# The written order of all 742 steps of an attention kernel, in place of tick tables that give every batch one pattern

## The chip, the cores and the metric

The kernel runs on one core of one Trainium2 chip. The metric is device time in microseconds (us) of one launch, from inputs in device memory to the output there. Five engines have a queue of instructions each and run it in order: PE (TensorE, matmuls and transposes), DVE (VectorE), ACT (ScalarE), POOL (GpSimd) and SP (SyncE, which here issues nearly all DMAs). They meet only at semaphores.

## The reference

The input x is 4 batches x 256 tokens x 512. Cut to what matters:

```python
xn = layernorm(x)
qkv = xn @ qkv_w + qkv_b                     # 512 -> 3*512, 32 heads of 16
q, k = rope(q), rope(k)
probs = softmax(q @ k.T / 4 + causal mask)   # 256 x 256 per head
s = (probs @ v) @ out_w + out_b
logits = xn @ router_w.T                     # 4 experts, the best 2 kept
gates = softmax(best two of logits)
delta = sum_e gates[e] * (xn @ A[e].T) @ B[e].T * 4
out = x + s * silu(delta)
```

## The kernel before, in words

A batch is two tiles of 128 tokens. Everything is written by hand for the five queues. One list, ORDER, names the steps of the whole launch; each engine's program walks through this same list and emits, for each step, the instructions (and waits) that it has in that step. So the list sets the order in each of the five queues, and nothing else sets it. The kinds of step, with b the batch, t the token tile, and what each engine does:

- weights i (8 of them), experts, bias: ACT makes a rounded upper part of a weight piece (L482), DVE (the first four) or POOL (L427, the other four) the lower part. The products of the projections are made in three passes of such parts.
- ln_stats, ln_apply, xt: DVE statistics, POOL root, DVE normalising into xn (L621), PE transposes xn (L790), ACT and DVE make x_hi (L489) and x_lo (L626).
- proj b.t.c.k: PE, a quarter k (of 4) of the product for column group c. c = 0 is q, c = 1 is k (512 columns, three matmuls, L763 to L765, and a bias matmul L770 with the last quarter), c = 2 and 3 are v with the expert columns (288 and 292 columns). After the last quarter, q and k are rotated: DVE twice (L638, L640), POOL adds (L432). v goes through DVE alone (L659).
- qkt b.t.w: PE transposes the rotated q or k (L806); ACT, DVE twice (L673, L676) and POOL (L441) split it into three bf16 parts in the tile parts.
- stack b.u: SP issues six DMAs (L371) that lay the parts of four heads (unit u, of 8 per batch) over one another in the tile stack. SP first waits until all four qkt of the batch are done (parts_ready) and, from the second batch on, until the scores of the same unit of the batch before have been made (t_full).
- seed, row, rmax n (96 of each, three per unit): ACT writes the mask into a PSUM bank (L528), PE adds scores (L821), DVE takes the row maxima (L686). There are two such banks, so seed n waits for rmax n-2.
- msplit, mt s (one for each pair of units, 16 in all): POOL splits the maxima, PE transposes them (L830), ACT copies them (L513) and issues a DMA (L518) into stack.
- tt n: PE makes the transposed scores less the maxima (L847, two banks t_bank), ACT the exponential (L540) into one of ten buffers probs, POOL the causal mask (L461).
- pv, ov s: PE multiplies the probabilities of a pair by v (L871, 32 records), ACT copies the result (L551).
- otok, ctxt, wo: transposes back (L880, L887), normalisation (L694, L695), and the output projection (quarters, L763 to L770), then DVE (L755), POOL (L468) and a store by SP (L377).
- gate_a, gate_b, gmt, delta: the routing on DVE with an exponential on ACT, PE (L894, L905, L906), ACT (L575), DVE (L748).

All PE results of xt, proj, qkt, mt, otok, ctxt, gmt, delta and wo share three PSUM banks (misc_bank) that are handed out in the order of the list.

The list comes from plan (which the diff replaces, with its tables). In the kernel before, five tables give each step a tick: ATTENTION one tick for each of four pairs in a batch, ROW one for each other step of a batch, and FIRST, SECOND and LAST replace some of ROW's in batch 0, 1 and 3. The ticks are shifted by 400 a batch and sorted. So batches 1 to 3 repeat one pattern, but for these replacements; the attention steps repeat it in batch 0 as well.

Of the kernel before, what the change touches and what calls it, by code (L numbers as in the profile page):

```python
# [34 lines left out]

ATTENTION = {
    ("seed", 0): (-36, -37, -23, -31), ("rmax", 0): (-25, 9, -17, -16), ("row", 0): (-12, -16, -9, -12),
    ("rmax", 1): (-12, 1, -10, 3), ("seed", 1): (-8, -35, -21, -13), ("row", 1): (0, -5, 0, 1),  # L40
    ("seed", 2): (10, 13, 2, -6), ("seed", 3): (13, 4, 7, 4), ("row", 2): (14, 33, 20, 11),
    ("rmax", 2): (15, 17, 4, 7), ("rmax", 3): (40, 26, 32, 35), ("seed", 4): (41, 46, 30, 37),
    ("seed", 5): (45, 48, 54, 47), ("row", 3): (46, 39, 30, 24), ("rmax", 4): (63, 50, 51, 52),
    ("rmax", 5): (65, 54, 55, 56), ("row", 4): (66, 52, 44, 56), ("row", 5): (66, 56, 72, 66),
# [6 lines left out]
ROW = {
    ("ln_stats", 0): -495, ("ln_apply", 0): -440, ("ln_stats", 1): -431, ("xt", 0): -406, ("ln_apply", 1): -400,
    ("xt", 1): -383, ("proj", 0, 0): (-375, 9), ("proj", 1, 0): (-343, 4), ("proj", 1, 1): (-315, 3),
    ("proj", 0, 1): (-306, 7), ("qkt", 1, 0): -264, ("proj", 0, 2): (-257, 0), ("stack", 1): -241, ("stack", 0): -223,
    ("proj", 0, 3): (-219, 1), ("qkt", 1, 1): -205, ("stack", 3): -205, ("qkt", 0, 0): -189, ("stack", 2): -183,
    ("qkt", 0, 1): -161, ("stack", 5): -120, ("proj", 1, 3): (-58, 0), ("proj", 1, 2): (-42, 7), ("stack", 4): -40,
    ("stack", 6): 140, ("stack", 7): 148, ("gate_a",): 297, ("gate_b",): 342, ("gmt",): 419, ("otok", 0, 0): 473,
    ("delta", 0): 525, ("otok", 1, 0): 547, ("ctxt", 0, 0): 561, ("otok", 0, 1): 576, ("ctxt", 0, 1): 627,  # L60
    ("otok", 1, 1): 634, ("delta", 1): 656, ("wo", 0): (669, 12), ("ctxt", 1, 0): 712, ("ctxt", 1, 1): 744,
    ("wo", 1): (795, 4),
}

FIRST = {
    ("bias",): -1875, ("ln_stats", 1): -1229, ("ln_stats", 0): -1195, ("ln_apply", 1): -1184, ("weights", 0): -1182,
    ("xt", 0): -1180, ("ln_apply", 0): -1177, ("stack", 1): -1134, ("weights", 1): -1115, ("weights", 2): -1101,
    ("weights", 3): -1079, ("xt", 1): -1054, ("weights", 4): -1050, ("proj", 0, 0): (-1018, 15),
    ("weights", 5): -1015, ("proj", 1, 0): (-913, 39), ("proj", 0, 1): (-869, 11), ("stack", 0): -847,
    ("proj", 1, 1): (-804, 8), ("qkt", 0, 0): -717, ("qkt", 0, 1): -716, ("qkt", 1, 0): -715, ("qkt", 1, 1): -715,  # L70
    ("proj", 1, 2): (-712, 1), ("stack", 7): -668, ("stack", 2): -626, ("proj", 0, 3): (-621, 8), ("stack", 3): -559,
    ("weights", 6): -451, ("stack", 4): -361, ("proj", 0, 2): (-361, 8), ("stack", 6): -310,
    ("proj", 1, 3): (-217, 0), ("weights", 7): -163, ("stack", 5): -128, ("experts",): 379,
}

SECOND = {
    ("ln_stats", 0): -1378, ("ln_stats", 1): -1343, ("ln_apply", 1): -1274, ("xt", 0): -824,
    ("proj", 0, 1): (-583, 17), ("proj", 0, 0): (-579, 17), ("ln_apply", 0): -534, ("xt", 1): -482,
    ("proj", 0, 2): (-466, 6), ("proj", 1, 0): (-412, 39), ("proj", 1, 2): (-358, 15), ("proj", 1, 1): (-276, 19),
    ("qkt", 0, 1): -178, ("qkt", 1, 1): -175, ("qkt", 0, 0): -166, ("qkt", 1, 0): -164, ("proj", 0, 3): (-149, 13),  # L80
    ("proj", 1, 3): (-84, 29),
}

LAST = {
    ("gate_a",): 113, ("gate_b",): 313, ("gmt",): 463, ("delta", 1): 491, ("delta", 0): 499, ("otok", 0, 0): 504,
    ("otok", 0, 1): 695, ("ctxt", 0, 0): 875, ("otok", 1, 0): 875, ("ctxt", 1, 0): 955, ("ctxt", 0, 1): 1041,
    ("otok", 1, 1): 1370, ("wo", 0): (1408, 1421, 1438, 1458), ("ctxt", 1, 1): 1556,
    ("wo", 1): (1646, 1673, 1791, 1808),
}


def plan(NB, NU):

    NG = NU // 2
    at = {}  # L100
    for s in range(NB * NG):
        for name, tick in ATTENTION.items():
            kind, i = name[0], name[1:]
            if kind in ("seed", "row", "rmax", "tt"):
                step = (kind, 6 * s + i[0])
            else:
                step = (kind, s)
            at[step] = 100 * s + (tick[s % NG] if isinstance(tick, tuple) else tick)
    for b in range(NB):
        ticks = dict(ROW)  # L110
        if b == 0:
            ticks.update(FIRST)
        if b == 1:
            ticks.update(SECOND)
        if b == NB - 1:
            ticks.update(LAST)
        for name, tick in ticks.items():
            step = name[:1] + (b,) + name[1:]
            if name[0] in ("proj", "wo"):
                parts = tick if len(tick) == 4 else [tick[0] + tick[1] * k for k in range(4)]  # L120
                for k in range(4):
                    at[step + (k,)] = 100 * NG * b + parts[k]
            else:
                at[step] = 100 * NG * b + tick
    order = sorted(at, key=at.get)
    for kind in ("weights", "ln_stats", "ln_apply", "xt", "seed", "row", "rmax", "msplit", "mt", "mrow", "tt", "pv", "ov",
                 "gate_a", "gate_b", "gmt", "delta"):
        in_turn = iter(sorted(step for step in order if step[0] == kind))
        order = [next(in_turn) if step[0] == kind else step for step in order]
# [821 lines left out]
```

## Time and profile before

| | |
|---|---|
| three runs | 250.29, 251.03 and 253.16 us, median 251.03 |
| the profiled execution | 252.79 us, of which its span (first to last instruction) 251.0 us |
| busy in the span | PE 220.1 us, DVE 172.5, ACT 147.7, POOL 128.3 |
| mean granted TensorE clock | 0.97 |

The profiled execution is 1.8 us longer than its span and 0.7% longer than the median. A busy time is the time in which at least one instruction of the engine ran; the page also gives the time per group of instructions, the waits, and a chain of work followed back from the end. Granted clock 1.00 is 2.4 GHz, 0.5 is 1.2 GHz. Times below are in us from the start of the span.

### The profile page before, as it was taken

To read this page: it belongs to the slowest core of one execution; us is meant where nothing else is said; L and a number is where in the kernel's file an instruction comes from. 1 tells how busy PE (TensorE), PEld (TensorE's weight loads), DVE (VectorE), ACT (ScalarE), POOL (GpSimd) and SP (SyncE) were. 2 spreads that over 40 slices of the span, in tenths; PEclk is the share of its full clock that TensorE was granted. 3 is DMA by queue.
4 is the path that set the end of the run, shared out by engine and by line. 5 is a ranking of instruction groups with operands and counts; after the bars stand their busy time and mean duration, and the time that the engine had idled before them with its cause. 6 is when DMAs were issued, how large, how long until landed. Compare 5 with 4: busy or idle time off the path is not lost.

```text
span 251.0 us, 5362 instructions
## 1 busy us (share of the span) xinstructions
PE 220.1 (88%) x1792; PEld 164.4 (65%) x1792; DVE 172.5 (69%) x362; ACT 147.7 (59%) x294; POOL 128.3 (51%) x239
## 2 busy tenths in 40 slices
PE   7779699869686889999999999999999879978992
PEld 7657587645464567888668778786596446645671
DVE  6677953765498975668999656689985785851451
ACT  2560331548465974367978543589795898764420
POOL 7258873426275544636666445564664451654212
PEclk9999999999977999999999999999999999979798
DMA  7895015555403545530035455400345555011002
GB/s 241 280 406 198 3 29 104 100 100 102 75 4 63 102 85 103 95 67 4 2 71 101 86 133 124 85 3 2 68 89 96 124 134 95 2 46 44 3 0 84
DMA packets 15672, 22.29 MB, mean 89 GB/s; under 512 B 5150, under 2 KB 5150, under 8 KB 15646
## 3 DMA queue, kind: packets, MB, share of 16 engines
...
## 4 chain that ended last, share of the span: by engine, by line
PE 45%; DVE 15%; SPq 13%; ACT 8%; issue 7%; POOL 7%; DMA 4%; POOLq 1%; ACTq 0%; DVEq 0%
SPq L371 12%; PE o_bank L871 8%; PE misc_bank L763 7%; PE misc_bank L764 6%; PE misc_bank L765 6%; PE t_bank L847 5%; PE row_bank L821 5%; DVE mx L686 4%; ACT probs L540 4%; ACT row_bank L528 2%; DVE part_rest L673 2%; POOL w_lo L427 2%; DMA stack<-in_w_all 2%; DVE parts L676 2%; PE misc_bank L880 2%
## 5 line engine op out<-in xcount | busy, mean ns | idle before, releaser
L686 DVE TENSOR_REDUCE mx<-row_bank 128x2 f32<-128x512 f32 (+1 forms) x96 | 64.4, 685 | 24.6 <-PE row_bank L821 24.2
L528 ACT ACTIVATE row_bank<-row_seed 128x512 f32<-128x512 bf16 x96 | 57.0, 607 | 25.5 <-DVE mx L686 25.2
L461 POOL TENSOR_SCALAR_AFFINE_SELECT probs<-probs 128x256 f32<-128x256 f32 (+1 forms) x96 | 45.1, 487 | 34.6 <-ACT probs L540 33.4
L540 ACT ACTIVATE probs<-t_bank 128x512 f32<-128x512 f32 x96 | 53.8, 602 | 1.4 <-PE t_bank L847 1.0
L763 PE MATMUL misc_bank<-w_hi,x_hi 128*128 128x512 f32 (+2 forms) x128 | 48.0, 375 | 3.6 <-issue 1.6
L821 PE MATMUL row_bank<-stack 96*128 96x128 bf16 (+1 forms) x256 | 36.8, 248 | 12.1 <-ACT row_bank L528 8.9
L764 PE MATMUL misc_bank<-w_lo,x_hi 128*128 128x512 f32 (+2 forms) x128 | 44.4, 347 | 0.0
L765 PE MATMUL misc_bank<-w_hi,x_lo 128*128 128x512 f32 (+2 forms) x128 | 44.4, 347 | 0.0
L847 PE MATMUL t_bank<-stack 99*128 99x256 bf16 (+1 forms) x256 | 33.9, 249 | 3.0 <-ACT probs L540 1.1
L821 PEld LDWEIGHTS row_bank<-stack 96*128 96x128 bf16 x256 | 16.7, 98 | 26.4 <-issue 22.3
L763 PEld LDWEIGHTS misc_bank<-w_hi,x_hi 128*128 128x128 f32 x128 | 24.2, 189 | 7.7 <-DVE rope_sin_part L640 2.1
L432 POOL TENSOR_TENSOR qk_rot<-qk_rot,rope_sin_part 128x512 f32<-128x512 f32 x16 | 20.4, 1282 | 15.1 <-DVE rope_sin_part L640 15.1
L441 POOL TENSOR_TENSOR parts<-part_rest,parts 128x512 bf16<-128x512 f32 x16 | 18.6, 1160 | 18.1 <-DVE parts L676 18.1
L847 PEld LDWEIGHTS t_bank<-stack 99*128 99x128 bf16 x256 | 18.9, 99 | 11.7 <-issue 9.2
L871 PE MATMUL o_bank<-probs,v_ones 128*17 128x128 f32 (+1 forms) x512 | 25.6, 344 | 0.9 <-POOL probs L461 0.8
L765 PEld LDWEIGHTS misc_bank<-w_hi,x_lo 128*128 128x128 f32 x128 | 24.2, 189 | 2.8
L764 PEld LDWEIGHTS misc_bank<-w_lo,x_hi 128*128 128x128 f32 x128 | 24.3, 190 | 1.9
L468 POOL TENSOR_TENSOR fin<-fin,xs 128x512 f32<-128x512 f32 x8 | 10.2, 1273 | 24.7 <-DVE fin L755 24.7
L871 PEld LDWEIGHTS o_bank<-probs,v_ones 128*17 128x17 f32 x512 | 13.8, 101 | 12.7 <-issue 3.7
L638 DVE TENSOR_TENSOR qk_rot<-misc_bank,rope_t 128x512 f32<-128x512 f32 x16 | 11.0, 687 | 13.4 <-PE misc_bank L770 13.2
L498 ACT ACTIVATE parts<-misc_bank 128x512 bf16<-128x512 f32 x16 | 9.3, 601 | 14.1 <-PE misc_bank L806 11.6
L551 ACT ACTIVATE o_t<-o_bank 128x512 f32<-128x512 f32 x16 | 9.5, 594 | 13.0 <-PE o_bank L871 13.0
(105 smaller groups left out, 339.2 us busy)
## 6 DMA issues: line engine op xcount, KB each, us to landing
stack<-parts SPq DMA_DIRECT2D x192, 64.0 KB, 2.3
...
```

Of the source, the lines that this page charges most:

```text
L371: sp.dma_start(stack[D * slot:D * (slot + 1), :, 4 * u:4 * u + 4, :], parts[D * u:D * (u + 1), qp:4 + kp:3 + kp - qp, :, :]).then_inc(stac ...
L432: pool.tensor_tensor(qk_rot[:, t, w, :], qk_rot[:, t, w, :], rope_sin_part[:, r % 2, :], ALU.add).then_inc(rope_done, 1)
L461: pool.affine_select(out=own, in_=own, compare_op=ALU.is_ge, fill=0.0, base=0, pattern=[[0, heads], [1, P]], channel_multiplier=-1).then_i ...
L528: nc.scalar.activation(row_bank[n % 2][:, :], row_seed[:, 0 if n % 3 == 0 else 1, :], ACT.Copy).then_inc(row_seeded, 1)
L540: nc.scalar.activation(probs[:, n % NPR, :], t_bank[n % 2][:, :], ACT.Exp, scale=SCALE).then_inc(exp_done, 1)
L686: dve.tensor_reduce(m[:, h0:h1, t], row_bank[n_ % 2][:, :].rearrange("p (h n) -> p h n", h=h1 - h0), AX.X, ALU.max).then_inc(row_max, 1)
L763: pe.matmul(bank, hi, rhs_hi, start=(k == 0), stop=False)
L764: pe.matmul(bank, hi, rhs_lo, start=False, stop=False)
L765: last = pe.matmul(bank, lo, rhs_hi, start=False, stop=(k == KC - 1 and bias_of is None))
L821: last = pe.matmul(bank[:, j, :], stack[0:96, 0, 4 * u + h, t * P:(t + 1) * P], stack[0:96, 1, 4 * u + h, 0:width], start=False, stop=True ...
L847: last = pe.matmul(bank[:, j, :], stack[0:99, 1, 4 * u + h, kb * P:(kb + 1) * P], stack[0:99, 0, 4 * u + h, q0:S], start=(j == 0), stop=Tr ...
L871: last = pe.matmul(o_bank[32 * h:32 * h + D + 1, j * S + kb * P:(j + 1) * S], v_ones[:, b % 2, kb, 8 * h + 2 * g + j, :], probs[:, n % NPR ...
```

## The change

The tick tables are deleted. A string, TURNS, writes the list out: a word for each step, or for several of the same kind with `*`. Steps of most kinds are taken in turn, so their word is the kind alone; stack, proj, qkt, otok, ctxt and wo carry their indices, and the quarters of a proj or wo that follow one another stand in one word (proj.0.1.1.012). All 742 steps are those of before. The functions that emit instructions aren't touched: each engine has the same instructions with the same rules for their waits. What moves is their order, in every queue, and with it the misc_bank that a step gets.

```diff
-ATTENTION = {
-    ("seed", 0): (-36, -37, -23, -31), ("rmax", 0): (-25, 9, -17, -16), ("row", 0): (-12, -16, -9, -12),
...
-FIRST = {
-    ("bias",): -1875, ("ln_stats", 1): -1229, ("ln_stats", 0): -1195, ("ln_apply", 1): -1184, ("weights", 0): -1182,
...
+TURNS = """
+bias ln_stats*2 ln_apply*2 weights xt weights xt seed weights*3 proj.0.0.0.0123 proj.0.0.1.0123 proj.0.1.1.012
+weights proj.0.1.1.3 qkt.0.0.0 experts proj.0.1.0.0123 qkt.0.0.1 qkt.0.1.1 proj.0.0.3.012 qkt.0.1.0
+proj.0.1.2.01 proj.0.0.3.3 ln_stats*2 stack.0.0 stack.0.1 proj.0.1.2.23 proj.0.0.2.0 proj.0.1.3.01 proj.0.0.2.1
+ln_apply*2 proj.0.0.2.23 xt proj.0.1.3.23 xt proj.1.0.1.0 weights stack.0.2 proj.1.0.1.12 gate_a row
+proj.1.1.1.0 seed row rmax*2 proj.1.0.1.3 proj.1.1.1.12 seed row rmax weights seed row seed rmax proj.1.1.1.3
+proj.1.1.3.0 seed row rmax proj.1.1.3.1 gate_b row rmax proj.1.1.3.23 proj.1.0.0.01 msplit seed*2 row rmax seed
+proj.1.0.0.23 proj.1.1.0.0 mt row*2 rmax*2 seed*2 proj.1.1.0.1 ln_stats proj.1.1.2.0123 stack.0.3 row rmax row
+tt seed proj.1.1.0.2 ln_stats tt*2 row rmax*2 msplit proj.1.1.0.3 seed*2 tt stack.0.4 row rmax row tt*2 seed
+rmax seed gmt proj.1.0.2.01 mt proj.1.0.2.2 row ln_apply*2 proj.1.0.3.0 rmax stack.0.5 seed row rmax seed
+proj.1.0.2.3 proj.1.0.3.123 xt row*2 rmax*2 msplit tt*2 xt stack.0.7 qkt.1.1.1 qkt.1.0.1 seed*2 pv ov qkt.1.0.0
+qkt.1.1.0 tt*2 proj.2.1.0.0 stack.0.6 proj.2.1.0.1 mt row*2 rmax tt*2 seed rmax seed proj.2.1.0.23 proj.2.1.1.0
...
+row tt rmax row seed rmax otok.2.0.0 otok.2.0.1 stack.3.6 seed tt*2 row*2 wo.1.1.01 ov rmax*2 seed*2 tt msplit
+row rmax tt row rmax ctxt.1.1.1 seed*2 pv ov mt row tt wo.1.1.2 gate_a row stack.3.7 rmax*2 seed*2 wo.1.1.3 tt
+row tt rmax seed row rmax msplit seed gmt otok.2.1.0 otok.2.1.1 tt*2 row*2 rmax ctxt.2.0.0 ctxt.2.0.1 tt*2 seed
+pv rmax seed mt tt row rmax seed tt row rmax delta wo.2.0.012 seed tt*2 row rmax row rmax msplit ov wo.2.0.3
+ctxt.2.1.0 gate_b tt ctxt.2.1.1 tt pv mt tt ov tt delta wo.2.1.012 tt*2 wo.2.1.3 tt gmt tt pv tt*2 otok.3.0.0 ov
+delta*2 otok.3.0.1 pv ov ctxt.3.0.0 otok.3.1.0 ctxt.3.1.0 otok.3.1.1 ctxt.3.0.1 wo.3.0.01 ctxt.3.1.1 wo.3.0.23
+wo.3.1.0123
+"""
 def plan(NB, NU):
...
+    in_turn = {kind: iter(args) for kind, args in kinds.items()}
+    order = []
+    for word in TURNS.split():
+        word, _, times = word.partition("*")
+        kind, *args = word.split(".")
+        if kind in in_turn:
+            order += [(kind,) + next(in_turn[kind]) for _ in range(int(times or 1))]
+        elif kind in ("proj", "wo"):
+            order += [(kind,) + tuple(int(i) for i in args[:-1]) + (int(k),) for k in args[-1]]
+        else:
+            order.append((kind,) + tuple(int(i) for i in args))
     return order
```

The list of before, for the same part of the launch, puts stack 0.1 ahead of 0.0, and then 0.7, 0.2, 0.3, 0.4, 0.6 and 0.5; its first row stands after 24 of the quarters of q and k and 20 of v, and both weights 4 and 5 stand ahead of the first rotation (after proj.0.0.0.3).

## Rows read from the trace of the kernel before

**Rows 1.** Busy time of each engine in four stretches; PEclk is the granted clock.

```profile
8.00:90.00 82.00, 65.19 (x439) 48.77 (x437) 58.57 (x105) 41.18 (x76) 44.94 (x62) 0.96 0.48 119
90.00:191.00 101.00, 99.34 (x876) 76.91 (x876) 76.94 (x169) 68.39 (x144) 53.45 (x103) 1.00 0.37 70
191.00:235.00 44.00, 38.33 (x369) 24.49 (x368) 26.38 (x61) 33.75 (x70) 20.94 (x49) 0.93 0.32 72
235.00:251.00 16.00, 10.81 (x79) 7.76 (x78) 5.99 (x15) 2.02 (x5) 2.55 (x2) 0.93 0.08 33
```

**Rows 2.** Timeline of PE: start, us, what, [idle before <- what ended it].

```profile
45.60 0.40 PE L821 MATMUL row_bank<-stack 96*128 96x128 bf16 x4
...
67.99 0.40 PE L821 MATMUL row_bank<-stack 96*128 96x128 bf16 x4 [1.79 <-DMA stack<-parts]
...
90.00 1.49 PE L871 MATMUL o_bank<-probs,v_ones 128*17 128x256 f32 x32 [0.56 <-POOL probs L461]
...
191.08 1.50 PE L871 MATMUL o_bank<-probs,v_ones 128*17 128x256 f32 x32
...
235.03 1.95 PE L871 MATMUL o_bank<-probs,v_ones 128*17 128x256 f32 x32
```

**Rows 3.** The chain that ended last, in order of time: start, us, what.

```profile
33.39 1.18 POOL parts L441
34.59 0.68 SPq L371
...
65.64 2.30 DMA stack<-parts
```

**Rows 4.** What SP waited for, and SP's issues of line 371 (ns min/median/max).

```profile
SPq L371 <- POOL parts L441: 43.3, 4, 11.9
L371 SPq DMA_DIRECT2D stack<-parts x192: 585/594/1900, 34.6 to 211.5; - x192
```

**Rows 5.** Timeline of POOL, the first 25 us.

```profile
15.36 5.40 POOL L427 TENSOR_TENSOR w_lo<-stack,w_hi 128x1160 fp32r<-128x1160 f32 x2 [7.51 <-ACT w_hi L482]
21.57 1.29 POOL L432 TENSOR_TENSOR qk_rot<-qk_rot,rope_sin_part 128x512 f32<-128x512 f32 x1
```

**Rows 6.** Timeline of PE in the steady stretch: the distance between starts is the pace.

```profile
93.47 0.40 PE L763 MATMUL misc_bank<-w_hi,x_hi 128*128 128x512 f32 x1
93.70 0.40 PE L764 MATMUL misc_bank<-w_lo,x_hi 128*128 128x512 f32 x1
...
111.37 0.29 PE L764 MATMUL misc_bank<-w_lo,x_hi 128*128 128x288 f32 x1
111.50 0.29 PE L765 MATMUL misc_bank<-w_hi,x_lo 128*128 128x288 f32 x1
...
112.44 0.60 PE L880 MATMUL misc_bank<-ident,o_t 128*128 128x128 f32 x4
112.87 0.61 PE L847 MATMUL t_bank<-stack 99*128 99x128 bf16 x6
113.32 0.60 PE L821 MATMUL row_bank<-stack 96*128 96x256 bf16 x4
```

**Rows 7.** The page, part 5: count | busy, mean ns | idle before, releaser.

```profile
L686 DVE TENSOR_REDUCE mx<-row_bank 128x2 f32<-128x512 f32 (+1 forms) x96 | 64.4, 685 | 24.6 <-PE row_bank L821 24.2
L528 ACT ACTIVATE row_bank<-row_seed 128x512 f32<-128x512 bf16 x96 | 57.0, 607 | 25.5 <-DVE mx L686 25.2
L540 ACT ACTIVATE probs<-t_bank 128x512 f32<-128x512 f32 x96 | 53.8, 602 | 1.4 <-PE t_bank L847 1.0
```

**Rows 8.** Two DVE lines one by one: count, duration ns min/median/max.

```profile
L676 DVE CAST parts<-part_rest x16: 426/428/1040, 27.7 to 175.2; 128x512 bf16<-128x512 f32 x16
L621 DVE TENSOR_SCALAR xn<-xs,ln_mv,ln_rs x8: 537/540/1507, 6.9 to 140.7; 128x512 f32<-128x512 f32 x8
```

**Rows 9.** Timeline of PE: its first transpose and its last matmul.

```profile
7.90 0.60 PE L790 MATMUL misc_bank<-ident,xn 128*128 128x128 f32 x4
...
246.09 0.40 PE L770 MATMUL misc_bank<-bias_rows,pick_rows 128*128 128x512 f32 x1
```

More of the change, by code:

```diff
@@ L53 @@
[L53 to L63, printed above, removed]
@@ L65 @@
-FIRST = {
-    ("bias",): -1875, ("ln_stats", 1): -1229, ("ln_stats", 0): -1195, ("ln_apply", 1): -1184, ("weights", 0): -1182,
[L67 to L89, printed above, removed]
@@ L92, in plan @@
-def plan(NB, NU):
[L99 to L129, printed above, removed]
@@ new lines @@
+rmax*2 pv seed*2 row rmax proj.2.0.3.3 row rmax seed ov seed msplit stack.1.4 proj.2.0.1.3 ctxt.0.0.0 row rmax
+tt*2 proj.2.1.2.01 seed ln_apply proj.2.1.2.23 otok.0.1.0 tt otok.0.1.1 mt row rmax row rmax tt seed stack.1.6
+delta*2 seed proj.2.1.3.0123 tt stack.1.5 row rmax ctxt.0.0.1 tt seed row rmax stack.1.7 qkt.2.0.0 seed
+proj.2.0.2.0123 tt qkt.2.1.0 tt row rmax qkt.2.1.1 row qkt.2.0.1 stack.2.0 rmax msplit tt*2 wo.0.0.0123 seed row
+ln_apply rmax xt gate_b seed*2 pv xt row rmax tt*2 row rmax mt proj.3.0.1.0123 seed row rmax seed ctxt.0.1.0 row
@@ new lines @@
+rmax stack.2.2 msplit tt*2 stack.2.1 ov proj.3.0.0.01 seed proj.3.0.0.2 seed proj.3.0.0.3 tt ctxt.0.1.1 row*2
+rmax*2 mt tt pv ov tt stack.2.4 tt stack.2.3 wo.0.1.0 seed wo.0.1.12 seed row tt row stack.2.5 rmax*2 gmt seed
+wo.0.1.3 seed tt*2 row*2 rmax seed rmax pv msplit seed stack.2.6 row rmax tt row rmax seed*2 tt proj.3.1.1.01
+row mt gate_a rmax row seed rmax tt proj.3.1.1.23 proj.3.1.0.0 row rmax seed row tt proj.3.1.0.1 rmax
+proj.3.1.0.2 stack.2.7 seed msplit seed tt*2 row rmax row rmax proj.3.1.0.3 ov proj.3.0.2.01 seed*2 mt row tt
@@ new lines @@
+rmax row seed rmax seed gate_b pv ov tt proj.3.0.2.23 row rmax tt row rmax msplit qkt.3.0.0 qkt.3.0.1 qkt.3.1.0
+pv seed*2 qkt.3.1.1 tt*2 stack.3.0 proj.3.1.2.01 row rmax mt row tt*2 proj.3.1.2.2 proj.3.1.3.0 rmax
+proj.3.1.3.1 seed*2 proj.3.1.3.2 proj.3.1.2.3 proj.3.1.3.3 row tt row tt rmax*2 otok.1.1.0 seed*2 otok.1.0.0
+otok.1.0.1 ov tt row rmax tt row stack.3.1 rmax msplit delta*2 seed*2 stack.3.2 proj.3.0.3.0123 tt*2 stack.3.3
+row*2 rmax ctxt.1.0.0 mt pv rmax seed*2 stack.3.4 otok.1.1.1 ctxt.1.0.1 row tt rmax tt stack.3.5 row rmax seed*2
@@ new lines @@
+ctxt.2.1.0 gate_b tt ctxt.2.1.1 tt pv mt tt ov tt delta wo.2.1.012 tt*2 wo.2.1.3 tt gmt tt pv tt*2 otok.3.0.0 ov
+delta*2 otok.3.0.1 pv ov ctxt.3.0.0 otok.3.1.0 ctxt.3.1.0 otok.3.1.1 ctxt.3.0.1 wo.3.0.01 ctxt.3.1.1 wo.3.0.23
+wo.3.1.0123
+"""
+def plan(NB, NU):
+    kinds = {
+        "weights": [(0, i) for i in range(8)], "bias": [(0,)], "experts": [(0,)],
+    }
+    for kind in ("ln_stats", "ln_apply", "xt", "delta"):
+        kinds[kind] = [(b, t) for b in range(NB) for t in range(2)]
+    for kind in ("seed", "row", "rmax", "tt"):
+        kinds[kind] = [(n,) for n in range(3 * NB * NU)]
+    for kind in ("msplit", "mt", "pv", "ov"):
+        kinds[kind] = [(s,) for s in range(NB * NU // 2)]
+    for kind in ("gate_a", "gate_b", "gmt"):
+        kinds[kind] = [(b,) for b in range(NB)]
+    in_turn = {kind: iter(args) for kind, args in kinds.items()}
[9 more added lines that the diff above has]
+            order.append((kind,) + tuple(int(i) for i in args))
```

11 lines of the change are left out of this document (5 added, 6 removed), and 4 rows, old and new, of the table ATTENTION.

## The prediction, made before the changed kernel was run

> **What bounds the kernel now.** I read the stages first [rows 1]. From 90 to 191 us PE is busy 99.34 of 101.00 us at the full clock: there PE itself is the bound. From 8 to 90 it is busy only 65.19 of 82 us, and from 191 to 235 38.33 of 44, both with part of the time at 1.2 GHz (clock 0.96 and 0.93). So the question for a change of order is how much of these two ends it can bring to the state of the middle.
>
> How much work is there? Between the pv of 90.00 and that of 191.08 us [rows 2] the old list has exactly two batches' worth of steps, less one xt. PE was busy 99.3 us for them; so a batch is some 49.7 us of PE, and four are 199 us. PE starts at 7.90 and its last matmul ends at 246.49 [rows 9]: 238.6 us for 199 of work. Some 40 us are lost, and by the pv of 90.00 I count (below, by the same prices) 58 of work done in 82 us, so 24 of the loss lie in front and nearly all the rest behind 191.
>
> Why in front? The chain of work [rows 3] shows it: the last split of q and k of batch 0 ends at 34.57, and from 34.59 on SP issues the 48 stack DMAs of that batch without a pause until 65.6; the last lands at 67.9. In PE's timeline [rows 2] a row of unit 5, whose DMAs come last in the old list, starts at 67.99 after waiting for that landing. 31.05 us for 48 issues is 0.65 each, 3.9 a unit, and a landing takes 2.3 more. Unit 0, wanted first, is issued second: its row starts at 45.60. While SP goes through the units out of the order in which they are used, PE consumes the projections of batch 1 and then has nothing else.
>
> **The change, part by part.** No instruction is added or removed. The edits are moves.
>
> *Prices on PE* are distances between starts in the steady stretch [rows 6]: 0.23 us for a matmul of 512 columns, 0.13 for one of 288, 0.43 to 0.44 for four transposes, 0.22 for a row or tt step (two tt steps from 112.87 to 113.32). So a quarter of q or k is 0.70, with the bias 0.93, a quarter of v 0.40; a pv takes 1.4 to 1.5 [rows 2].
>
> *Batch 0 up to the first row.* The new list has 19 quarters of q and k (13.3, and 0.9 for four biases), 16 of v (6.4), four xt and four qkt (3.5) ahead of row 0: 24.1 us on PE, from 7.90 to 32.0 with no wait. What decides is when unit 0 lands. POOL's queue comes first: before, both w_lo passes (5.40 us from 15.36) stand ahead of the first rotation, which starts at 21.57 [rows 5]. Now only one pass does and the second comes after two rotations. Without waits POOL's work after 15.36 is 5.40 + 4 x 1.29 + 4 x 1.18 = 15.3 us, so all four splits end at 30.6 instead of 34.57; the DVE instructions that feed them are spread likewise. Bounds: 30.6 and the old 34.57; I take 30.6, since PE has each qkt's input ready earlier than POOL can take it. Unit 0 is now issued first: 30.6 + 3.9 + 2.3 = 36.8 for row 0, against 45.60. PE waits 4.8 us there.
>
> *Rows of batch 0.* The units land at 36.8 and every 3.9 us after that, in the order 0 to 5, 7, 6. Adding up PE's steps between, I find unit 2 wanted at 45.9 (landing 44.6), unit 5 at 59 (56.3), unit 6 at 68 (64.1): the swap of 6 and 7 costs nothing, for unit 6 is the later one and still in time. ACT, though, waits for all eight units before the first qkt of batch 1; that comes up at some 63.5, and the last unit is there at 64.1.
>
> *To the first row of batch 1.* From row 0 to row 24 stand 24 quarters of q and k with six biases (18.2), 16 of v (6.4), 23 rows and 16 tt (8.6), two xt and four qkt (2.6), a pv and small ones (1.9): 37.7 us. SP's second round starts once the four splits of batch 1 are done. From 64.1 there follow a copy on ACT (0.6, as L528 [rows 7]), on DVE four times a subtraction (0.69, as L686) and a cast (0.43 to 1.04 [rows 8]), and POOL's 1.18: 70.4 to 72.8. I take 71.7. Unit 0 of batch 1 lands at 71.7 + 6.2 = 77.9; PE would be there at 36.8 + 37.7 = 74.5. So row 24 is at 77.9, 3.4 us lost; it was near 86.6 before, with 8 us of later projections still to do. SP's wait for such splits was 43.3 us in four waits [rows 4], so its queue has room.
>
> *The middle.* After row 24 there remain 199 - 24.1 - 37.7 = 137.2 us of PE work. In the steady stretch PE idled 1.7 of 101 us [rows 1]; until the tenth pv the new list has 83 us, which by that rate is 1.4 of waiting. I take twice that, 2.8, because each batch has its own pattern now; bounds 0 and 6. One sign for the low side comes from the lists: a row can be issued only after the row two before it has gone through DVE's maximum and ACT's seed, 0.69 + 0.61 us [rows 7]. Fifteen of the 94 such distances are shorter than that plus the hand-overs in the old list on PE, one in the new.
>
> *The last pairs.* There ACT comes near to PE. Between the tenth and the fourteenth pv the new list has 31.3 us of PE work and, at 0.54 a step when back to back, 33 of ACT (22 seeds, 24 exponentials, copies, small DMAs). The old list is worse off, with no projections left: ACT 33.75 busy of 44 from 191 on, PE 38.33 [rows 1]. For the new list the loss is at least the 2 us by which ACT exceeds PE; if PE keeps only the old busy share, 0.87, it is 6.2 on 42 us. I take 5, nearer to the row.
>
> *The tail.* From the last pv at 235.03 [rows 2] to the end of PE at 246.49 PE has 10.2 us of work, so 1.3 of waiting, and 4.5 us follow for the last addition and store up to 251.0. The new list has the same chain in nearly the same order; I take 1.0 and 4.5.
>
> *The sum.* 77.9 + 137.2 + 2.8 + 5 + 1.0 + 4.5 = 228.4 us of span. The profiled execution took 252.79 for a span of 251.0, so 1.8 on top: 230.2; and the median of the runs is 0.993 of the profiled one: 228.5 us.
>
> *A cost that the sum leaves out.* The cast L676 takes 0.43 us alone and up to 1.04, the normalisation L621 0.54 and up to 1.51 [rows 8], the long ones while POOL is at work. A tighter list gives more such meetings: at the longest, all 16 and all eight, 9.8 + 7.8 us of DVE time, of which some part is there already; DVE isn't the bound in most stages, so I add nothing and leave 4 us in the range. The Trainium skill (SBUF — State Buffer, "Who interferes with whom") says that VectorE in a two-port mode and GpSimd lock each other out for a whole instruction. By that rule a cast behind a 1.18 us POOL instruction would take up to 1.6 us; the rows show at most 1.04, so the full price isn't seen here, and the sum would rise by at most those same few us where DVE is awaited.
>
> **The rivals.** *ACT-bound end.* The last six pairs gain nothing: PE does there as it did in the old end, where by my prices 31.8 us of work took the 44 us from pv 191.08 to pv 235.03. The new end has 42 of PE work, so 58 us, 16 lost where I put 5: 239.5. For it speaks ACT at 33.75 of 44; against it that the old end has only 6.4 us of PE work a pair (five pairs) for 6.8 of busy ACT, the new 7.0, so PE has something to do while ACT catches up.
>
> *Front given back.* What PE gains until row 24 is work of batch 2 done early; if the later batches stay paced by the splits and SP's 31 us a batch, PE waits at each first row and ends as before: 249 to 253. Against: 31 of SP stands against 49.7 of PE a batch.
>
> *Slower: uncovered hand-overs.* The row, maximum, seed loop costs PE 1.3 us each time it isn't covered. If ACT and DVE get to their steps late, because in their queues seeds and maxima now stand behind other steps that wait on PE, it would happen at rows whose PE distance looks long. From some 19 uncovered rows of 94 beyond my sum it is as slow as before; with 25 it is 260. For it: ACT already waits 25.5 us in all for maxima [rows 7]. Against it: the count of short distances above.
>
> *Nothing late.* Row 24 isn't late, ACT's tie costs nothing: 228.5 less 3.4, 5 and half the middle is 219.
>
> **How the numbers follow.** The forecast has 0.65, the ACT-bound end 0.15, front given back 0.07, slower 0.05, nothing late 0.08. The range of 218 to 242 takes in the forecast with its bounds, the better case and the ACT-bound end. A change within 1% (2.5 us) is about what a measurement of this kernel can't tell from none. Faster by more: 0.65 + 0.15 + 0.08 = 0.88; same 0.07; slower 0.05.
>
> **What would show it.** SP's first issue of line 371 near 31 us, the first row near 36.8, the row of batch 1's unit 0 near 78; PE idle in front by 10 us and not 24; in the last pairs ACT busy above 0.85 of the time; a PE busy share near 0.94. If SP's first issue stays at 34.6, the POOL step is wrong and some 4 us are missing. The prediction is wrong if PE waits for seeds throughout, or if DVE, with 172.5 us of work, becomes what PE waits for between the fourth and ninth pv, which I checked by queue sums alone.

## The result, and the profile after

The changed kernel takes 235.05 us (median of four runs, 232.65 to 235.76) against 252.09 for the kernel before in the same comparison: the ratio is 0.9329, with a 95% interval of 0.9219 to 0.944. The forecast was 228.5, in a range of 218 to 242. The profiled execution took 234.48 us for a span of 232.7. Ratios, here and below, leave out executions more than 1.5% above the fastest of the same kernel, so they can differ by some tenths of a per cent from the quotient of the medians beside them.

The stages of the changed kernel, as in [rows 1]; the third ends at its last pv, where that of [rows 1] ended too.

```profile
8.00:90.00 82.00, 73.53 (x521) 56.99 (x522) 70.59 (x129) 46.24 (x85) 48.70 (x67) 0.98 0.49 119
90.00:191.00 101.00, 95.97 (x936) 74.50 (x928) 80.39 (x171) 77.77 (x160) 56.28 (x116) 1.00 0.44 85
191.00:217.00 26.00, 23.37 (x237) 16.81 (x234) 16.29 (x35) 19.27 (x41) 14.81 (x32) 1.00 0.26 63
217.00:233.00 16.00, 10.52 (x79) 7.69 (x78) 6.14 (x14) 3.15 (x8) 2.92 (x3) 0.98 0.09 34
```

In front PE idles 8.5 us of 82 instead of 16.8. The middle, though, idles 5.0 of 101 where it idled 1.7. The 44 us from 191 to the last pv have become 26. PE's busy time fell too, from 220.1 to 209.8 us for the same instructions. Part of that would be the clock's: with the two levels of the grant, a mean of 0.970 over 251.0 us is some 15 us at 1.2 GHz, and 0.992 over 232.7 us some 4 (both estimates, from the means alone). Line numbers are lower by 27 than before: L821 (row) is L794, L371 (stack issues) L344, L441 (last part of a split) L414, L676 (cast) L649.

PE's timeline at the steps that the forecast names, as in [rows 2]: rows 0, 1, 24, 27, 90 and 93, and the last pv.

```profile
39.81 0.40 PE L794 MATMUL row_bank<-stack 96*128 96x128 bf16 x4
42.98 0.38 PE L794 MATMUL row_bank<-stack 96*128 96x256 bf16 x2 [2.02 <-ACT row_bank L501]
...
83.31 0.40 PE L794 MATMUL row_bank<-stack 96*128 96x128 bf16 x4 [0.18 <-DMA stack<-parts]
87.07 0.40 PE L794 MATMUL row_bank<-stack 96*128 96x128 bf16 x4 [0.90 <-DMA stack<-parts]
...
195.90 0.61 PE L794 MATMUL row_bank<-stack 96*128 96x128 bf16 x6 [1.12 <-DMA stack<-parts]
200.05 0.40 PE L794 MATMUL row_bank<-stack 96*128 96x128 bf16 x4 [0.40 <-DMA stack<-parts]
...
217.59 1.50 PE L844 MATMUL o_bank<-probs,v_ones 128*17 128x256 f32 x32
```

Rows 24, 27, 90 and 93 are the first uses of units 0 and 1 of batch 1 and of units 6 and 7 of batch 3, and each waits for its stack. That sends the reader to SP. Its stack issues, taken batch by batch (count, duration ns min/median/max, start of the first and of the last issue), first of the kernel before, then of the changed one:

```profile
L371 SPq DMA_DIRECT2D stack<-parts x48: 585/594/1257, 34.6 to 65.6; - x48
L371 SPq DMA_DIRECT2D stack<-parts x48: 585/593/1858, 76.3 to 109.2; - x48
L371 SPq DMA_DIRECT2D stack<-parts x48: 585/594/1900, 125.9 to 160.3; - x48
L371 SPq DMA_DIRECT2D stack<-parts x48: 585/594/1429, 176.9 to 211.5; - x48
```

```profile
L344 SPq DMA_DIRECT2D stack<-parts x48: 591/593/1606, 33.5 to 64.7; - x48
L344 SPq DMA_DIRECT2D stack<-parts x48: 585/593/1467, 76.5 to 109.7; - x48
L344 SPq DMA_DIRECT2D stack<-parts x48: 585/594/1566, 120.0 to 153.0; - x48
L344 SPq DMA_DIRECT2D stack<-parts x48: 585/594/1742, 163.3 to 197.6; - x48
```

Each batch is a round of 48 issues that lasts 31 to 35 us in both kernels (I name a round by its batch, 0 to 3). Between a round's last issue and the next round's first stand the landing, the four splits of the next batch, and nothing else that SP does. These gaps, from issue to issue, were 10.7, 16.7 and 16.6 us; now they are 11.8, 10.3 and 10.3. Round 3 begins 13.6 us earlier. With first issue, rounds, gaps and what follows the last issue (39.5, now 35.1) the span adds up exactly in both kernels: of the 18.3 us between the spans, 12.7 lie in the second and third gap, 4.4 behind the last issue, 1.1 before the first, 0.1 in the rest. This is the time as SP's queue sees it, and by itself not the cause: in the kernel before, the two long gaps (109 to 126 and 160 to 177 us) lie in the stretch in which PE idled 1.7 us of 101. PE waited there for a stack at one row of the whole launch, the one of batch 0 at 67.99 [rows 2]:

```profile
PE row_bank L821 <- DMA stack<-parts: 1.8, 1, 1.8
```

PE's own account is another one. Take from the start of a step the PE work done before it, at the prices of the prediction (an estimate): by this the changed kernel is ahead by some 12 us at pv.2, 11 at pv.10 and 18 at the last pv, so the lead is made in front and behind pv.10, and the middle only keeps it. In front the difference lies between row 0 and row 24, first before, then after (columns as in [rows 1]):

```profile
45.60:86.64 41.04, 31.61 (x256) 21.66 (x255) 29.29 (x61) 25.36 (x51) 18.71 (x38) 0.92 0.42 76
39.81:83.31 43.50, 40.53 (x295) 30.98 (x294) 38.90 (x73) 28.03 (x55) 27.03 (x47) 1.00 0.41 74
```

What fills a gap is seen in POOL's timeline, whose L441 (now L414) ends a split: the first and the last of batch 2's four, before and after.

```profile
113.47 1.17 POOL L441 TENSOR_TENSOR parts<-part_rest,parts 128x512 bf16<-128x512 f32 x1 [1.35 <-DVE parts L676]
...
124.66 1.17 POOL L441 TENSOR_TENSOR parts<-part_rest,parts 128x512 bf16<-128x512 f32 x1 [0.77 <-DVE parts L676]
```

```profile
113.92 1.16 POOL L414 TENSOR_TENSOR parts<-part_rest,parts 128x512 bf16<-128x512 f32 x1 [3.51 <-DVE parts L649]
...
118.81 1.17 POOL L414 TENSOR_TENSOR parts<-part_rest,parts 128x512 bf16<-128x512 f32 x1 [0.36 <-DVE parts L649]
```

The first split comes at the same time in both: ACT's copy for it waits for the last stack of the batch before. The other three follow within 4.9 us instead of 11.2, because the written list has the four qkt steps close together and the tick tables spread them.

### The profile page after: what moved, and what is told of

Its sections match the earlier page's. It is cut to its first block, busy times and chain, and to the rows that moved or that the text cites. A ratio compares the mean times of both kernels' runs of the same rounds, so it can differ in the third digit from the quotient of the medians.

```text
span 232.7 us, 5362 instructions
## 1 busy us (share of the span) xinstructions
PE 209.8 (90%) x1792; PEld 162.4 (70%) x1792; DVE 177.9 (76%) x362; ACT 148.2 (64%) x294; POOL 129.2 (56%) x239
## 4 chain that ended last, share of the span: by engine, by line
PE 39%; SPq 23%; DVE 20%; issue 7%; DMA 5%; ACT 4%; POOL 1%; POOLq 1%; DVEq 0%; ACTq 0%
SPq L344 21%; PE misc_bank L736 8%; PE misc_bank L737 7%; PE misc_bank L738 7%; PE row_bank L794 5%; DVE part_rest L646 4%; PE t_bank L820 4%; DVE mx L659 3%; PE o_bank L844 3%; DMA stack<-in_w_all 2%; DMA stack<-parts 2%; DVE parts L649 2%; PE misc_bank L853 2%; DVE x_lo L599 1%; DMA o_t<-in_bias 1%
## 5 line engine op out<-in xcount | busy, mean ns | idle before, releaser
L659 DVE TENSOR_REDUCE mx<-row_bank 128x2 f32<-128x512 f32 (+1 forms) x96 | 62.8, 683 | 17.2 <-PE row_bank L794 17.2
L501 ACT ACTIVATE row_bank<-row_seed 128x512 f32<-128x512 bf16 x96 | 56.0, 605 | 19.2 <-DVE mx L659 18.1
L434 POOL TENSOR_SCALAR_AFFINE_SELECT probs<-probs 128x256 f32<-128x256 f32 (+1 forms) x96 | 46.4, 498 | 34.7 <-ACT probs L513 33.8
L513 ACT ACTIVATE probs<-t_bank 128x512 f32<-128x512 f32 x96 | 53.8, 599 | 14.7 <-PE t_bank L820 12.7
L736 PE MATMUL misc_bank<-w_hi,x_hi 128*128 128x512 f32 (+2 forms) x128 | 48.6, 379 | 3.7 <-DVE rope_sin_part L613 1.4
L794 PE MATMUL row_bank<-stack 96*128 96x128 bf16 (+1 forms) x256 | 34.3, 246 | 9.0 <-ACT row_bank L501 5.1
L820 PE MATMUL t_bank<-stack 99*128 99x256 bf16 (+1 forms) x256 | 32.6, 246 | 0.0
L794 PEld LDWEIGHTS row_bank<-stack 96*128 96x128 bf16 x256 | 17.0, 97 | 20.6 <-issue 11.4
L844 PE MATMUL o_bank<-probs,v_ones 128*17 128x128 f32 (+1 forms) x512 | 23.9, 327 | 0.0
L414 POOL TENSOR_TENSOR parts<-part_rest,parts 128x512 bf16<-128x512 f32 x16 | 19.0, 1186 | 7.9 <-DVE parts L649 7.9
L844 PEld LDWEIGHTS o_bank<-probs,v_ones 128*17 128x17 f32 x512 | 13.1, 97 | 9.2 <-issue 2.1
L441 POOL TENSOR_TENSOR fin<-fin,xs 128x512 f32<-128x512 f32 x8 | 10.3, 1285 | 13.1 <-DVE fin L728 13.1
L649 DVE CAST parts<-part_rest 128x512 bf16<-128x512 f32 x16 | 14.1, 884 | 0.5
```

The lines of the kernel that those rows point to most:

```text
L434: pool.affine_select(out=own, in_=own, compare_op=ALU.is_ge, fill=0.0, base=0, pattern=[[0, heads], [1, P]], channel_multiplier=-1).then_i ...
L501: nc.scalar.activation(row_bank[n % 2][:, :], row_seed[:, 0 if n % 3 == 0 else 1, :], ACT.Copy).then_inc(row_seeded, 1)
L513: nc.scalar.activation(probs[:, n % NPR, :], t_bank[n % 2][:, :], ACT.Exp, scale=SCALE).then_inc(exp_done, 1)
L659: dve.tensor_reduce(m[:, h0:h1, t], row_bank[n_ % 2][:, :].rearrange("p (h n) -> p h n", h=h1 - h0), AX.X, ALU.max).then_inc(row_max, 1)
L736: pe.matmul(bank, hi, rhs_hi, start=(k == 0), stop=False)
L794: last = pe.matmul(bank[:, j, :], stack[0:96, 0, 4 * u + h, t * P:(t + 1) * P], stack[0:96, 1, 4 * u + h, 0:width], start=False, stop=True ...
```

## The experiments

The first runs are about the missing 6.5 us in front, where the trace shows DVE held up beside POOL. (The runs came in three groups, each on one chip with the kernel before beside it, so ratios of different groups compare kernels across chips.) DVE's timeline in the changed kernel has a cast of batch 0's split and, later, two products of the gate, 128x16 each:

```profile
22.46 2.91 DVE L649 CAST parts<-part_rest 128x512 bf16<-128x512 f32 x1
...
38.96 2.43 DVE L688 TENSOR_TENSOR g_eq<-g_eq,before 128x16 f32<-128x16 f32 x2
```

POOL's timeline at the same times:

```profile
21.12 2.75 POOL L400 TENSOR_TENSOR w_lo<-stack,w_hi 128x1160 fp32r<-128x1160 f32 x1
23.83 1.26 POOL L405 TENSOR_TENSOR qk_rot<-qk_rot,rope_sin_part 128x512 f32<-128x512 f32 x1
...
38.88 2.38 POOL L400 TENSOR_TENSOR wo_lo<-probs,wo_hi 128x1024 fp32r<-128x1024 f32 x1 [3.32 <-ACT wo_hi L455]
```

The cast ends at 25.37, just after the second POOL instruction, and the first product, 2.34 us by itself, ends with the third (the second takes 0.16). ACT pays for the second case, and with it PE at row 1, whose seed stands behind the gate's exponential in ACT's queue:

```profile
42.13 0.21 ACT L541 ACTIVATE g_exp<-g_exp 128x8 f32<-128x8 f32 x1 [3.33 <-DVE g_exp L693]
42.25 1.10 ACT L501 ACTIVATE row_bank<-row_seed 128x512 f32<-128x512 bf16 x2
```

**Four kernels on one chip: the changed one, each collision taken away, both.** The first is the changed kernel itself.

> The changed kernel with nothing altered, as the measure for the three kernels beside it on the same chip. Both theories expect its time of the first comparison, 235.1 us give or take 0.7, and in its trace a weight subtraction on POOL over which one cast of batch 0's split on DVE takes over 2 us, and row.1 about 2 us late behind the gate's exponential on ACT.

235.62 us, ratio to before 0.9283 (0.9249 to 0.9316). Row 1 waited 2.01 us as expected; the longest cast was only 1.53 us this time, so how long that one is held varies from one execution to the next.

```
-   if kind == "weights" and step[2] >= 4:        (POOL)
+   if kind == "weights" and step[2] in (4, 6, 7):
-   if kind == "weights" and step[2] < 4:         (DVE)
+   if kind == "weights" and step[2] in (0, 1, 2, 3, 5):
```

> The lower part of weight tile 5 is made by DVE instead of POOL; the order is the same. Theory A (the front is short by collisions of DVE with POOL's long subtractions, and what is lost there comes back at the end): DVE has 1.7 us free at 18.8, where the subtraction of some 1.3 us goes, the first cast falls from 2.91 to under 1 us, the four splits of batch 0 end near 31 instead of 33.5, row.0 starts near 37.5 instead of 39.8, PE's wait of 1.36 us at 27.2 shrinks, and the time falls by 1.5 to 3 us, to 232 to 233.5. Theory B (PE has enough other work there, and later the second round of stack loads sets row.24): row.0 comes earlier by 2 us and row.24 by under 0.5, and the time stays within 0.7 us of the changed kernel. Against both: the subtraction on DVE delays the rope products behind it by 1.3 us, and the splits come no earlier.

Ratio 0.9187 (0.9145 to 0.9229), 1.0% below the changed kernel, whose interval it doesn't touch; median 233.66. In its profiled execution, of 235.31 us, the longest cast is 1.05 us, SP's first issue comes at 31.4 and row 0 at 37.54, and row 24 at 82.36, where it was 83.31. By the two ratios it gains 2.4 us, by the medians 2.0: theory A.

```
- ... proj.1.0.1.12 gate_a row proj.1.1.1.0 ... proj.1.1.3.1 gate_b row rmax ... msplit seed*2 row ... mt row*2 rmax*2 seed*2 ...
+ ... proj.1.0.1.12 row proj.1.1.1.0 ... proj.1.1.3.1 row rmax ... msplit seed*2 gate_a row ... mt row*2 rmax*2 seed*2 gate_b ...
```

> Both halves of batch 0's gate are moved some 10 us later in the order, the first to behind the first two seeds after msplit.0, the second to behind mt.0; POOL has no long instruction there. Theory A: the two products of the gate that took 2.4 us on DVE take under 0.3, ACT no longer holds seed.1 for 3.3 us, row.1 starts without its wait of 2.0 us, and the time falls by 1 to 2 us, to 233 to 234. Theory B: row.1 comes 2 us earlier and the rows behind it wait longer for the stack loads or for the row maxima; row.24 moves by under 0.5 us and the time stays within 0.7 us of the changed kernel.

Ratio 0.9224 (0.9194 to 0.9253), median 233.88: 0.6% below, the two intervals just overlapping. All eight products take 168 to 176 ns, row 1 starts at 40.68 with no wait, row 24 at 81.60, but row 90 now waits 2.11 us for its stack instead of 1.12. Theory A: 1.5 of the 2.0 us are left at the end.

> Both edits together. Theory A: the two gains add, 3 to 4.5 us, so 230.5 to 232, which is within 4 us of the 228.5 forecast. Theory B: row.0 and row.1 come 2 and 4 us earlier, the rows after them wait for the stack units that SP issues one by one at 0.6 us a transfer, and the time is within 1 us of the changed kernel.

Ratio 0.918 (0.9144 to 0.9215), median 232.29. By the ratio that is no more than the first edit alone. The gains don't add in full: their sum would be 0.9128, just below the interval; the medians, 1.4 us apart, leave open whether the second edit still adds something. Row 24 is at 81.61 (in a profiled execution of 235.52 us), as with the gate's edit alone, and SP's round 1 begins at 75.1 in both.

So the collisions are real and worth about 1% of time. The rest of the gain and of the miss lay elsewhere.

**Parts of the change by themselves.** First the order of batch 0's units, undone in the new list and done alone in the old one.

```
- ... stack.0.0 stack.0.1 ... stack.0.2 ... stack.0.3 ... stack.0.4 ... stack.0.5 ... stack.0.7 ... stack.0.6 ...
+ ... stack.0.1 stack.0.0 ... stack.0.7 ... stack.0.2 ... stack.0.3 ... stack.0.4 ... stack.0.6 ... stack.0.5 ...
```

> The changed kernel, but batch 0's eight stack units are issued in the order of the kernel before (1, 0, 7, 2, 3, 4, 6, 5) at the same eight places. If the unit order carries a good part of the gain in front, row.0 waits one unit longer (some 3.5 us) and row.6 two units longer (some 4 more), the score of the front shifts by 4 to 7 us and the time rises by about as much, to 239 to 242. Rival: other waits in the front cover it (PE has projections of batch 1 to do meanwhile), and it rises by under 1.5 us.

238.19 us, ratio 0.9426 (0.9376 to 0.9477), 1.5% above the changed kernel's 0.9283. Between the two expectations: row 0 waits 3.32 us more, no more is added at row 6, and the 3.3 us stay to the end.

```profile
43.12 0.61 PE L794 MATMUL row_bank<-stack 96*128 96x128 bf16 x4 [3.32 <-DMA stack<-parts]
```

```
  FIRST:
-   ("stack", 1): -1134, ("stack", 0): -847, ("stack", 7): -668, ("stack", 2): -626, ("stack", 3): -559,
-   ("stack", 4): -361, ("stack", 6): -310, ("stack", 5): -128
+   ("stack", 0): -1134, ("stack", 1): -847, ("stack", 2): -668, ("stack", 3): -626, ("stack", 4): -559,
+   ("stack", 5): -361, ("stack", 6): -310, ("stack", 7): -128
```

> The kernel before with one part of the change alone: batch 0's stack units in order of use, 0 to 7. If the unit order is the front's gain by itself, row.0 starts 3.5 us earlier, the waits at rows 6 to 24 shrink, and the time falls by 4 to 6 us, to 246 to 248. Rival: the second round of issues and the half clock of the starved front keep the rest, and the time falls by under 2 us.

253.76 us, ratio 1.0027 (0.999 to 1.0065): nothing. In the old list row 0 is not waiting for its unit at all; it starts at 48.01 without a wait, because PE has other steps ahead of it.

```profile
48.01 0.40 PE L821 MATMUL row_bank<-stack 96*128 96x128 bf16 x4
```

Then hybrids of the two lists: plan() builds both and joins them behind a step.

```
+   first, then = new, old        (the other hybrid: old, new)
+   head = first[:first.index(("pv", 2)) + 1]
+   return head + [step for step in then if step not in head]
```

> The written order up to and with pv.2 (247 of 742 steps), then the remaining steps in the order that the tick tables give. From the offsets of the two profiles (time less the work done on PE, 33.5 us at pv.2 before and 21.6 after) the front is worth 11.9 us if the parts are independent: 239 to 241. Rival: the early front only runs into the old order's waits (the stacks of batch 1, the long waits of the last pairs), and under 8 us remain.

252.06 us, ratio 0.9943 (0.9903 to 0.9983). Up to pv.3 (97.81, against 96.90) PE is nearly as early as in the changed kernel; then it loses 10 us in one place. PE's row 34 and ACT's queue there (lines are higher by 102 than in the changed kernel):

```profile
113.34 1.10 PE L896 MATMUL row_bank<-stack 96*128 96x256 bf16 x4 [10.07 <-ACT row_bank L603]
```

```profile
100.34 1.09 ACT L615 ACTIVATE probs<-t_bank 128x512 f32<-128x512 f32 x2
112.11 0.60 ACT L573 ACTIVATE parts<-misc_bank 128x512 bf16<-128x512 f32 x1 [10.67 <-DMA stack<-parts]
112.60 1.11 ACT L603 ACTIVATE row_bank<-row_seed 128x512 f32<-128x512 bf16 x2
```

ACT's copy for qkt.2.1.0 may overwrite the parts only when batch 1's last stack has landed. SP had begun that round at 77.7 and no earlier than in the kernel before (76.3), though PE was ahead; the old list puts the copy where it is in time for a late PE. The seeds behind it wait, and PE with them. The stages around it (columns as in [rows 1]) show the clock's part: while PE stood idle the grant fell to 1.2 GHz (0.79 in the mean of the first stretch), stayed there for most of the second (0.53) and was full in the third.

```profile
99.80:113.30 13.50, 3.47 (x33) 3.17 (x30) 2.41 (x4) 2.83 (x7) 1.11 (x3) 0.79 0.49 88
113.30:118.00 4.70, 4.66 (x23) 4.07 (x24) 3.62 (x10) 3.97 (x8) 3.74 (x9) 0.53 0.02 5
118.00:125.00 7.00, 6.81 (x81) 4.98 (x80) 5.30 (x11) 4.87 (x12) 2.21 (x3) 1.00 0.01 2
```

> The tick tables' order up to and with pv.2, then the remaining steps in the written order. If the parts are independent this keeps the rest of the gain, 5 to 7 us, so 245 to 247; the two hybrids together then give the whole 17. Rival: the front's delay is covered by nothing and by itself brings the last pairs' half-clock stretches back: under 3 us of gain, 249 to 251.

252.87 us, ratio 1.0018 (0.9974 to 1.0062). At the joint it goes wrong in another way: what the new list has done early, projections of batch 2 above all, is done in one piece, in SP's round 1 unit 6 waits 8.3 us for the tt steps before it, and pv.3 comes at 118.36, 10 us later than before. From there to the last pv it takes 118.7 us where the kernel before takes 127.0: the written rest does keep 8 us, and the joint eats them. Neither half has the gain by itself. The end's part stands all the same, as the stretch from pv.10 to the last pv shows in the kernel before, in the changed one and in this hybrid:

```profile
191.08:235.03 43.95, 38.28 (x369) 24.49 (x369) 26.41 (x61) 33.67 (x69) 20.94 (x49) 0.93 0.32 72
179.00:217.59 38.59, 34.31 (x363) 24.13 (x362) 24.91 (x59) 29.04 (x63) 20.49 (x44) 1.00 0.34 77
198.38:237.01 38.63, 34.26 (x364) 24.14 (x363) 24.86 (x59) 29.06 (x63) 20.42 (x44) 1.00 0.34 76
```

In the other hybrid, with the old rest, it takes 42.77. So 5.4 us of the gain go with the written order of the end, whatever stands before it; by the prices of the prediction the new list also has some 1.6 us more of PE work there.

**The four qkt steps.** The rounds and gaps gave the next theory, that the place of these steps decides.

```
- qkt.2.0.0 ... tt qkt.2.1.0 tt row rmax qkt.2.1.1 row qkt.2.0.1 ... wo.0.0.0123 seed row ln_apply ... pv xt row
+ qkt.2.0.0 ... tt tt row rmax row ... wo.0.0.0 qkt.2.1.0 wo.0.0.123 seed row qkt.2.1.1 ln_apply ... pv xt qkt.2.0.1 row
- qkt.3.0.0 qkt.3.0.1 qkt.3.1.0 pv seed*2 qkt.3.1.1 ... proj.3.1.3.3 row tt row ... otok.1.0.1 ov
+ qkt.3.0.0 pv seed*2 ... proj.3.1.3.3 qkt.3.0.1 row tt qkt.3.1.0 row ... otok.1.0.1 qkt.3.1.1 ov
```

> The changed kernel, but in batches 2 and 3 the last three of the four qkt steps are moved some 5 to 9 us later among PE's steps, about as far apart as the kernel before has them; nothing else moves. Theory C, formed from the times of SP's stack issues: each batch's stacks are a round of 48 issues of 32 to 35 us one behind the other, the next round can begin only when the next batch's four splits are done, and what the written order saves over the tick tables is that the gap between two rounds is 9.8 us in place of 16. Then rounds 2 and 3 begin some 5 to 7 us and 10 to 13 us later, row.48 and row.72 wait for their stacks, and the time rises by 8 to 12 us, to 243 to 247. Rival (PE's own order sets the pace and the rounds have slack): under 2 us.

250.22 us, ratio 0.989 (0.9837 to 0.9943): six of 742 steps moved, and 15 of the 17 us are gone, more than expected. SP's rounds 2 and 3, and PE's rows 51 and 72, which now wait for their stacks:

```profile
L344 SPq DMA_DIRECT2D stack<-parts x48: 585/594/1987, 126.7 to 161.0; - x48
L344 SPq DMA_DIRECT2D stack<-parts x48: 585/593/1425, 179.8 to 213.4; - x48
```

```profile
141.80 0.61 PE L794 MATMUL row_bank<-stack 96*128 96x128 bf16 x4 [3.88 <-DMA stack<-parts]
...
185.36 1.04 PE L794 MATMUL row_bank<-stack 96*128 96x128 bf16 x6 [4.77 <-DMA stack<-parts]
```

Round 2 begins 6.7 us later than in the changed kernel and round 3 16.5, more than the two spreads: PE, late itself by then, reaches the first qkt of batch 3 at 162.49 instead of 155.03. The two waits shown are 8.7 of the 15 us; after each of them the grant stood at 1.2 GHz for a while (a mean of 0.72 from 137 to 149 us, 0.83 from 180 to 190). From pv.10 to the last pv it takes 37.55 us: the end's part stays, and what is lost is the front's lead. The rounds have no slack in the new list.

```
  ROW:
-   ("qkt", 1, 0): -264, ("qkt", 1, 1): -205, ("qkt", 0, 0): -189, ("qkt", 0, 1): -161
+   ("qkt", 1, 0): -264, ("qkt", 1, 1): -260, ("qkt", 0, 0): -256, ("qkt", 0, 1): -252
```

> The kernel before, but the four qkt steps of batches 2 and 3 follow one another within 12 ticks, where the first of them was. If the gap between rounds is by itself what costs the time, rounds 2 and 3 begin 6 and 12 us earlier and the time falls by up to 12 us, to 240 to 243. Rival: rounds begin that much earlier, but PE's order is fixed and PE was busy up to row.72, so the rows come no earlier and the time stays within 1% of 253; then the gain is the order of PE's steps and the earlier rounds together, neither alone.

259.18 us, ratio 1.0232 (1.0178 to 1.0285): slower, which neither side expected. Round 2 does begin at 120.8 instead of 125.9, but lasts 39.6 us, for the units' old contents are still in use: SP's waits for tt steps (L369) rise from 10.6 to 30.8 us. So round 3 is only 2 us earlier, and PE pays some 3 us at each of the two sets (1.26 at mt.5 alone) and gets nothing back.

```profile
L371 SPq DMA_DIRECT2D stack<-parts x48: 585/593/1658, 120.8 to 160.4; - x48
L371 SPq DMA_DIRECT2D stack<-parts x48: 585/596/1617, 174.9 to 212.4; - x48
```

```profile
SPq L369 <- PE t_bank L847: 30.8, 7, 12.8
```

```
  (the hybrid with new front, ROW:)
-   ("qkt", 1, 0): -264, ("qkt", 1, 1): -205, ("qkt", 0, 0): -189, ("qkt", 0, 1): -161
+   ("qkt", 1, 0): -165, ("qkt", 1, 1): -164, ("qkt", 0, 0): -163, ("qkt", 0, 1): -161
```

> The hybrid of new front and old rest, in which row.34 waited 10 us: ACT's cast of qkt.2.1.0, which waits for batch 1's last stack, stood ahead of seed.34. Here the first three qkt steps of batches 2 and 3 are moved to beside the fourth. If the front's lead of 12 us was lost in that wait alone, row.34 starts without it and part of the lead lasts: round 2 begins near 120, row.48 waits some 5 us for it, and the time is 243 to 247. Rival: the old rest loses the lead at its next waits, and the time stays above 250.

246.94 us, ratio 0.9753 (0.9696 to 0.981), inside the expected times: row 34 starts without its wait, and the front's lead lasts in part. (Row 48 waits 0.42 us and not the 5 expected.)

```profile
L446 SPq DMA_DIRECT2D stack<-parts x48: 585/594/1587, 120.7 to 154.6; - x48
L446 SPq DMA_DIRECT2D stack<-parts x48: 585/593/1793, 174.0 to 208.7; - x48
```

Round 2 begins at 120.7 as in the changed kernel, but the gap to round 3 is 19.4: in the old rest the qkt steps of batch 3 begin at 165.4, 8.6 us after the round before has landed.

**A version to beat both.** Both of the first edits (weight tile 5 on DVE, batch 0's gate later), and:

```
- ... xt gate_b seed*2 pv ...       + ... xt seed*2 pv ... stack.2.1 gate_b ov ...
- ... stack.1.6 ... stack.1.5 ...   + ... stack.1.5 ... stack.1.6 ...
- ... seed*2 wo.1.0.23 ... otok.2.0.1 stack.3.6   + ... seed*2 stack.3.6 wo.1.0.23 ... otok.2.0.1
```

> The changed kernel with five small edits: weight tile 5's lower part on DVE and batch 0's gate later (as in the two runs that were 1.0% and 0.6% faster than the changed kernel), the second half of batch 1's gate moved some 9 us later to where POOL is free, stack.1.5 issued before stack.1.6, and stack.3.6 ahead of the output store that stood before it. Each answers a wait of PE that the profiles show: row.46 1.55 us, row.39 1.0, row.90 1.8 to 2.1. If these waits are worth their length, 2 to 3.5 us below the kernel with the first two edits (232.3): 228.5 to 230.5. Rival: the stack rounds begin when they did and later rows wait instead: within 1 us of 232.3.

232.44 us, ratio 0.9168 (0.9124 to 0.9212). It beats both kernels, 1.2% below the changed one's 0.9283, but not the version with two edits: the rival. The waits at rows 39 and 46 are gone, row 90 still waits 2.04 us, and qkt.2.1.1 waits 2.10 for DVE where it waited 1.10. The chain that ended last suggests why nothing comes of it (shares of the span by engine): before, the changed kernel, this one.

```profile
PE 45%; DVE 15%; SPq 13%; ACT 8%; issue 7%; POOL 7%; DMA 4%; POOLq 1%; ACTq 0%; DVEq 0%
```

```profile
PE 39%; SPq 23%; DVE 20%; issue 7%; DMA 5%; ACT 4%; POOL 1%; POOLq 1%; DVEq 0%; ACTq 0%
```

```profile
SPq 47%; PE 14%; DVE 13%; DMA 9%; issue 8%; POOL 4%; ACT 3%; POOLq 1%; ACTq 0%
```

With PE's small waits taken away, SP's issues make half the chain, and nothing in these edits makes a round shorter. A second queue for part of the issues, or fewer and larger ones, might; neither was tried.

## Why the prediction came out as it did

The direction, the range and the two places (front and end) were right. The point was 6.5 us too low. Of the signs it named, a PE busy share near 0.94 came to 0.90 (209.8 of 232.7 us). By its own terms:

*Batch 0 up to the first row.* Splits done at 30.6, row 0 at 36.8: measured 33.5 and 39.81. The POOL order did what the forecast said; what failed is "I add nothing" for DVE beside POOL, for most of the 2.9 us. With that tile's subtraction on DVE the first issue came at 31.4 and row 0 at 37.54.

*To the first row of batch 1.* Forecast 77.9, measured 83.31, with round 1 at 76.5 where I had 71.7. Of these 4.8 us 2.9 come from the later round 0, and the rest from what follows its last landing, 9.5 us where I put 7.6. By PE's time less the work it has done, row 24 is 4.2 us behind the forecast; the last kernel above got 2.5 of them back.

*The reading of the old front* failed in one point: that it was starved because units were issued out of the order of use. Order of use alone is worth nothing in the old list and 3.6 us in the new one (1.5%). Between row 0 and row 24 the stacks held the old PE for 1.79 us only; the longer waits there are six rows on ACT's seeds, 5.2 us in all, and the mean grant was 0.92. In the new list two rows wait 2.3 us for seeds, and the grant is full.

*The middle.* 2.8 us put, 5.7 measured between row 24 and pv.9; inside the bounds. About half is rows 27 and 39 waiting for stacks, and row 46 behind a gate whose DVE instructions met POOL.

*The last pairs.* 5 put, 4.8 measured, but for another reason: the waits there are rows 90 and 93 on their stacks and an output projection on DVE (1.12), not ACT. (A wait of 1.26 us at 182.74 is put down to a seed, but the weight load of that row waited 1.54 us for its stack, to the same moment.) ACT is busy 0.83 of the time between the tenth and the fourteenth pv (28.90 of 34.98 us), near the 0.85 I named, and 0.74 from 191 to 217. The ACT-bound end didn't come.

*The tail and the rest.* 15.7 put for pv.15 to the end, 15.1 measured; by difference, the work up to there was priced 2 us too high; and I took the median at 0.993 of the profiled execution where it came to 1.002, which is 2.3 us. So 4.2 + 2.9 - 0.2 - 0.6 - 2.0 + 2.3 = 6.6.

*The rival "front given back"* got 0.07, on the ground that 31 us of SP stand against 49.7 of PE a batch. That compared the wrong thing: a round and its gap are some 43 us in the changed kernel and were up to 51 before, and the hybrid with the new front gave its lead back by just this mechanism, at the copy that waits for the round. The changed kernel escaped it because the same list moves the qkt steps and everything that depends on them. That the gain hangs on this (15 us lost when it is undone) stands nowhere in the forecast. It is a condition of the gain and not a part beside the others: the forecast took the saving as idle PE time filled in front and at the end, which PE's account bears out, and left out what keeps the front's lead through the middle. That the condition was met in the new list was luck as far as the forecast goes.

What stays open: how the front's part divides. The end's 5.4 us stay in the hybrid that has the written rest and in the run with late qkt steps. The front's lead of some 12 us is worth something only together with the places of the qkt steps: the front alone gave 0.6%, the close qkt steps alone cost 2.3%, both on the old rest gave 2.5%. Which of the moves in front makes the lead, beyond the unit order, no run here separates. How much a shorter round would give wasn't measured.
